# Segment attention: plain float32 products in place of three-part products, and the memory read as (sigma q1 · sigma k0) v0

### Which function is being tuned?

```python
q = (x @ Wq).reshape(Bsz, seq, H, DK).transpose(0, 2, 1, 3)      # k and v likewise
def step(carry, seg):
    mem, z = carry
    qq, kk, vv = seg
    sigma_q = jax.nn.elu(qq) + 1.0
    scores = jnp.einsum('bhsk,bhtk->bhst', qq, kk) / scale
    scores = jnp.where(causal_mask, scores, -jnp.inf)
    att_dot = jax.nn.softmax(scores, axis=-1) @ vv
    att_mem = sigma_q @ mem / (sigma_q @ z)
    sigma_k = jax.nn.elu(kk) + 1.0
    delta = vv - sigma_k @ mem / (sigma_k @ z)
    mem_new = mem + jnp.einsum('bhsk,bhsv->bhkv', sigma_k, delta)
    z_new = z + sigma_k.sum(axis=-2, keepdims=True).transpose(0, 1, 3, 2)
    att = beta * att_mem + (1.0 - beta) * att_dot
mem0 = jnp.zeros((Bsz, H, DK, DV), x.dtype)
z0 = jnp.ones((Bsz, H, DK, 1), x.dtype) / DK
```

### Which lines change?

The operands q, k, v, the probabilities and sigma are kept in float32 and no longer split; 24 products of 128 columns in each step become one plain float32 matmul each. The memory is not formed: TensorE makes sigma k0 · sigma q1 (with a column of 1/128 beside sigma k0 for z0), VectorE sums and normalizes it, TensorE turns it and multiplies it with v0. The projections keep their three parts.

```diff
-        qT = parts("qT", [P, 2, CHUNK])
-        kT = parts("kT", [P, 2, CHUNK])
-        v = parts("v", [P, CT, 256])
+        qT = sb("qT", [P, 2, CHUNK])
+        kT = sb("kT", [P, 2, CHUNK])
+        v = sb("v", [P, CT, 256])
 ...
 # gpsimd
-            pool.memset(ones[:, :], 1.0).then_inc(ones_ready, 1)
+            pool.memset(sk[:, :, :, P:P + 1], 1.0 / P).then_inc(z_ready, 1)
 ...
-                if nxt:
-                    split_sq(g + 1, (c + 1) % 2)
-                    if ahead:
-                        rest_of_weight(0, p)
-                    make_zq(g + 1)
-                if ahead:
-                    rest_of_weight(1, p)
-                    rest_of_weight(2, p)
+                if changes_weights(c, p):
+                    for i in range(3):
+                        rest_of_weight(i, p)
 ...
 # scalar, in a step
-                act.wait_ge(skt_done, g + 1)
-                act.activation(skp[0][:, :, :], r3(ad_ps[0][:, :], P), ACT.Copy).then_inc(skt_hi, 1)
                 if nxt:
                     project(g + 1, Q)
-                    project(g + 1, K, (0,))
+                    project(g + 1, K)
 ...
-                    act.activation(probT[0][:, h], s_ps[h][:, :], ACT.Copy).then_inc(pt_hi, 1)
 ...
-                    act.activation(mem[0][:, h], mem_ps[h][:, 0:256], ACT.Copy).then_inc(mem_hi, 1)
 ...
 # vector
+            def activate(gc, kind, halves=(0, 1)):
+                for j in halves:
+                    dve.wait_ge(half_ready, 4 * gc + kind + j + 1)
+                    s = sigma(kind, j)
+                    dve.scalar_tensor_tensor(out=s, in0=r3(e[:, j], P), scalar=1.0, in1=s,
+                                             op0=ALU.min, op1=ALU.add).then_inc(sig_done, 1)
+            def memory_scores(g, h):
+                dve.wait_ge(a_done, 2 * g + h + 1)
+                scores = a_ps[h][:, 0:2 * (P + 1)].rearrange("p (b t) -> p b t", b=2)
+                dve.tensor_reduce(asum[:, h, :], scores, AX.X, ALU.add).then_inc(asum_done, 1)
+                dve.wait_ge(asum_done, 2 * g + h + 1)
+                dve.reciprocal(arec[:, h, :], asum[:, h, :]).then_inc(arec_done, 1)
+                dve.wait_ge(arec_done, 2 * g + h + 1)
+                dve.tensor_tensor(an[:, h], scores[:, :, 0:P],
+                                  arec[:, h, :].unsqueeze(2).to_broadcast([P, 2, P]),
+                                  ALU.mult).then_inc(an_ready, 1)
 ...
                     dve.reciprocal(rr[:, h, :], rs[:, h, :]).then_inc(rr_done, 1)
+                    memory_scores(g, h)
 ...
-                    dve.tensor_tensor(probT[1][:, h], s_ps[h][:, :], probT[0][:, h].bitcast(F32),
-                                      ALU.subtract).then_inc(pt_ready, 1)
+                    dve.tensor_copy(probT[:, h], s_ps[h][:, :]).then_inc(pt_ready, 1)
 ...
-                    dve.tensor_tensor(mem[1][:, h], mem_ps[h][:, 0:256], mem[0][:, h].bitcast(F32),
-                                      ALU.subtract).then_inc(mem_ready, 1)
+                    dve.wait_ge(at_done, 2 * g + h + 1)
+                    dve.tensor_copy(anT[:, h], a_ps[h][:, 0:256]).then_inc(at_ready, 1)
 ...
-                    dve.reciprocal(rec[:, :], mem_ps[h][:, 256:512]).then_inc(rec_done, 1)
-                    dve.tensor_tensor(amr[:, :], mem_ps[h][:, 0:256], rec[:, :],
-                                      ALU.mult).then_inc(amr_done, 1)
 ...
 # tensor
-                        mm = mm3(pe, s_ps[h][:, tok], both(qT, slice(None), h, tok),
-                                 both(kT, slice(None), h, tok))
+                        mm = pe.matmul(s_ps[h][:, tok], qT[:, h, tok], kT[:, h, tok], start=True, stop=True)
 ...
-                        mm = pe.transpose(ad_ps[0][:, i * P:(i + 1) * P], sk[:, h, b * P:(b + 1) * P], ident[:, :])
 ...
-                        mm = pe.matmul(mem_ps[h][:, 256:512], ones_r[:, :], zq[part][:, h],
-                                       start=(part == 0), stop=(part == 1))
+                        mm = pe.matmul(a_ps[h][:, b * (P + 1):(b + 1) * (P + 1)], sq[:, h, b * P:(b + 1) * P],
+                                       sk[:, h, b, :], start=True, stop=True)
+                    mm.then_inc(a_done, 1)
 ...
-                        mm = mm3(pe, mem_ps[h][:, b * P:(b + 1) * P], both(skp, slice(None), 2 * h + b),
-                                 both(v, slice(None), 2 * b, slice(h * P, (h + 1) * P)))
+                    pe.wait_ge(an_ready, 2 * g + h + 1)
+                        mm = pe.transpose(a_ps[h][:, b * P:(b + 1) * P], an[:, h, b, :], ident[:, :])
+                    mm.then_inc(at_done, 1)
 ...
-                        mm = mm3(pe, ad_ps[h][:, tok], both(v, slice(None), t, slice(h * P, (h + 1) * P)),
-                                 both(probT, slice(None), h, tok))
+                        mm = pe.matmul(ad_ps[h][:, tok], v[:, t, h * P:(h + 1) * P], probT[:, h, tok],
+                                       start=True, stop=True)
 ...
-                        mm = mm3(pe, mem_ps[h][:, b * P:(b + 1) * P],
-                                 both(mem, slice(None), h, slice(b * P, (b + 1) * P)),
-                                 both(sqp[c % 2], slice(None), h, slice(b * P, (b + 1) * P)))
+                        mm = pe.matmul(a_ps[h][:, 256 + b * P:256 + (b + 1) * P], v[:, 2 * b, h * P:(h + 1) * P],
+                                       anT[:, h, b * P:(b + 1) * P], start=True, stop=True)
```

More of the change, by code:

```diff
@@ L211, in both @@
             return pair[0][index], pair[1][index]
-        ones = sb("ones", [P, P])
-        ones_r = sb("ones_r", [P, P], F32R)
         mask = sb("mask", [P, P])
@@ L220, in segment_attention @@
         w = {n: parts("w" + n, [P, KD, 256]) for n in "qkv"}
-        qT = parts("qT", [P, 2, CHUNK])
-        kT = parts("kT", [P, 2, CHUNK])
-        v = parts("v", [P, CT, 256])
+        qT = sb("qT", [P, 2, CHUNK])
+        kT = sb("kT", [P, 2, CHUNK])
+        v = sb("v", [P, CT, 256])
         e = sb("e", [P, 2, 256])
         sq = sb("sq", [P, 2, 256])
[L226 to L231, removed]
+        sk = sb("sk", [P, 2, 2, P + 1])
         prob = sb("prob", [P, 2, CT, P])
-        probT = parts("probT", [P, 2, CT * P])
+        probT = sb("probT", [P, 2, CT * P])
         mx = sb("mx", [P, 2, CT])
@@ L237, in segment_attention @@
         rr = sb("rr", [P, 2, CT])
-        mem = parts("mem", [P, 2, 256])
+        asum = sb("asum", [P, 2, 2])
+        arec = sb("arec", [P, 2, 2])
+        an = sb("an", [P, 2, 2, P])
+        anT = sb("anT", [P, 2, 256])
         att = sb("att", [P, 2, CHUNK])
-        rec = sb("rec", [P, 256])
-        amr = sb("amr", [P, 256])
         bank = [psum("bank0"), psum("bank1")]
         s_ps = [psum("s0"), psum("s1")]
-        mem_ps = [psum("mem0"), psum("mem1")]
+        a_ps = [psum("a0"), psum("a1")]
         ad_ps = [psum("ad0"), psum("ad1")]
@@ L252, in segment_attention @@
         next_hi = sem("next_hi")
-        ones_ready = sem("ones_ready")
+        z_ready = sem("z_ready")
         beta_step = sem("beta_step")
@@ L256, in segment_attention @@
         filled = sem("filled")
-        hi_done = sem("hi_done")
+        half_ready = sem("half_ready")
         freed = sem("freed")
         sig_done = sem("sig_done")
[L260 to L263, removed]
         s_done = sem("s_done")
@@ L270, in segment_attention @@
         pt_done = sem("pt_done")
-        pt_hi = sem("pt_hi")
         pt_ready = sem("pt_ready")
[L273 to L279, removed]
+        a_done = sem("a_done")
+        asum_done = sem("asum_done")
+        arec_done = sem("arec_done")
+        an_ready = sem("an_ready")
+        at_done = sem("at_done")
+        at_ready = sem("at_ready")
         ad_done = sem("ad_done")
@@ L282, in segment_attention @@
         am_done = sem("am_done")
-        rec_done = sem("rec_done")
-        amr_done = sem("amr_done")
         att_done = sem("att_done")
@@ L297, in fill, with at_start @@
             return 6 * chunk + kind + j
[L299 to L306, removed]
+        def at_start(g):
+            return isinstance(g, int) and g == 0
         def changes_weights(c, p):
@@ L314, in seg, with sigma @@
             return ap.rearrange("p (b s t) -> p b s t", b=2, s=2)[:, :, s, :]
+        def sigma(kind, j):
+            return r3(sq[:, j], P) if kind == Q else sk[:, j, :, 0:P]
         @block.sync
@@ L347, in _ @@
         def _(pool):
-            pool.memset(ones[:, :], 1.0).then_inc(ones_ready, 1)
-            pool.wait_ge(ones_ready, 1)
-            pool.tensor_copy(ones_r[:, :], ones[:, :]).then_inc(ones_ready, 1)
+            pool.memset(sk[:, :, :, P:P + 1], 1.0 / P).then_inc(z_ready, 1)
             def take_gate(p):
@@ L355, in take_gate, with step @@
                 pool.tensor_copy(gate_p[:, :, :], gate[:, bass.ds(2 * p, 2), :]).then_inc(gate_ready, 1)
-            def step(g, c, nxt):
+            def step(g, c):
                 if c == 0:
-                    if not (isinstance(g, int) and g == 0):
```

(144 more changed lines are left out.)

### Where does the old version spend its time?

One profiled execution on the slowest core, in us unless ns is written; L12 is line 12 of the kernel. 1 busy time (PEld: TensorE's weight loads), 2 busy tenths in 40 slices (PEclk: granted clock), 3 DMA queues, 4 the chain that ended last, 5 costly groups with the idle time before them and its releaser, 6 DMA issues. The chain is left out here.

```text
span 2146.4 us, 34006 instructions
## 1 busy us (share of the span) xinstructions
PE 1954.3 (91%) x11470; PEld 1645.5 (77%) x11470; DVE 1424.7 (66%) x3420; ACT 1006.0 (47%) x2390; POOL 571.2 (27%) x510
## 2 busy tenths in 40 slices
PE   4999999999999999979995699999999999936886
PEld 3999999999999999858884477777777777724664
DVE  6566666666666666566654567676667676664885
ACT  3454545454545454453333344444444444454763
POOL 0232323232323232200000133333333333202432
PEclk9999999999999999879997699999999999977998
DMA  4101010101010101034421200000000000020000
GB/s 178 50 21 50 20 49 20 49 20 49 20 49 20 49 20 59 20 128 158 149 89 41 81 23 20 2 20 22 2 20 2 22 20 0 1 98 1 21 25 35
DMA packets 33412, 92.25 MB, mean 43 GB/s; under 512 B 3024, under 2 KB 4688, under 8 KB 31568
## 3 DMA queue, kind: packets, MB, share of 16 engines
q1 hardware_dynamic: 33360, 91.58, 11.8%
HBM read 66.41 MB, written 25.17 MB: 43 GB/s over the span
## 5 line engine op out<-in xcount | busy, mean ns | idle before, releaser
L1307 POOL TENSOR_TENSOR head_raw<-head_raw,x_rr 128x512 f32<-128x512 f32 x128 | 133.4, 1042 | 307.5 <-DVE x_rr L1390 307.5
L1340 ACT ACTIVATE head_raw<-head_raw,x_nb 128x256 f32<-128x256 f32 x256 | 128.5, 503 | 96.1 <-DVE x_nb L1410 96.1
L48 PE MATMUL a_bank<-a_wv_hi,xT_hi 128*128 128x256 f32 x512 | 144.5, 282 | 0.0
L49 PE MATMUL a_bank<-a_wv_lo,xT_hi 128*128 128x256 f32 x512 | 142.8, 279 | 0.0
L50 PE MATMUL a_bank<-a_wv_hi,xT_lo 128*128 128x256 f32 x512 | 142.7, 279 | 0.0
L365 POOL TENSOR_TENSOR a_prob<-a_prob,a_rr 128x512 f32<-128x512 f32 x64 | 67.3, 1073 | 259.1 <-DVE a_rr L573 259.1
L1405 DVE CUSTOM_DVE_ANT_0 head_raw<-x_s,t_mask 128x256 f32<-128x256 f32 x256 | 98.5, 422 | 51.2 <-PE x_s L50 44.7
L452 ACT ACTIVATE a_e<-a_bank 128x256 f32<-128x256 f32 x128 | 49.2, 384 | 176.3 <-PE a_bank L50 173.1
L472 ACT ACTIVATE a_prob<-a_prob,a_nb 128x128 f32<-128x128 f32 x256 | 99.3, 391 | 68.9 <-DVE a_nb L566 68.9
L535 DVE TENSOR_TENSOR a_kT_lo<-a_bank,a_kT_hi 128x512 fp32r<-128x512 f32 x64 | 44.3, 692 | 128.9 <-ACT a_kT_hi L454 128.9
L454 ACT ACTIVATE a_v_hi<-a_bank 128x512 fp32r<-128x512 f32 x64 | 38.3, 598 | 174.1 <-PE a_bank L50 174.1
(11 more groups left out here) (327 smaller groups left out, 6710.0 us busy)
## 6 DMA issues: line engine op xcount, KB each, us to landing
attT<-a_att SPq DMA_DIRECT2D x32, 512.0 KB, 2.6
head_raw<-attT SPq DMA_DIRECT2D x16, 1024.0 KB, 6.8
head_raw<-in_xw SPq DMA_DIRECT2D x8, 1024.0 KB, 4.8
X<-in_x SPq DMA_DIRECT2D x4, 1024.0 KB, 8.5
raw_q<-in_wq SPq DMA_DIRECT2D x8, 512.0 KB, 3.7
raw_k<-in_wk SPq DMA_DIRECT2D x8, 512.0 KB, 4.5
raw_v<-in_wv SPq DMA_DIRECT2D x8, 512.0 KB, 5.4
X<-in_wo SPq DMA_DIRECT2D x1, 4096.0 KB, 13.6
```

Source lines behind the costliest of these rows:

```text
L48: pe.matmul(out, lh, rh, start=first, stop=False)
L49: pe.matmul(out, lh, rl, start=False, stop=False)
L1307: pool.tensor_tensor(prob[:, t], prob[:, t], rr[:, t, :].unsqueeze(2).to_broadcast([P, 2, KEYS]), ALU.mult).then_inc(p_ready, 1)
L1340: ins = act.activation(prob[:, t, h, :], prob[:, t, h, :], ACT.Exp, bias=nb[:, t, h:h + 1], scale=X_SCALE, accum_out=rs[:, t, h:h + 1])
```

### How fast was the old version?

| what | value |
|---|---|
| median of 3 runs | 2147.67 us (2145.93 to 2147.75) |
| span of the profiled execution | 2146.4 us |
| TensorE (PE) busy | 1954.3 us, 91% of the span |
| VectorE (DVE) busy | 1424.7 us, 66% |
| ScalarE (ACT) busy | 1006.0 us, 47% |
| GpSimd (POOL) busy | 571.2 us, 27% |
| mean granted clock of TensorE | 0.959 of full speed |

### Faster or slower?

New time over old: 0.9461, so faster.

The kernel after takes 2031.32 us (median of 4 runs, 2030.72 to 2031.96) against 2147.65 us (2145.93 to 2147.75): a ratio of 0.9461, 95% interval 0.945 to 0.9472, 116.3 us less.

What follows compares the result with a forecast made beforehand. TensorE was taken to bound the changed stage. Saving 2.4 us a step, 76 us over 32 steps, plus 6 us in the last step gave 2147.7 - 76 - 6, about 2065 us; 2064 us was predicted, range 2042 to 2086.

Steps and rivals of the forecast that it cites:

- the price of a plain product: Attention steps: a plain float32 product of 128 columns takes 0.25 us against 0.331 three-part, so 24 take 6.0 instead of 7.94.
- TensorE bounds the stage: Steady steps: TensorE busy 636.98 of 640 us; its savings count fully, VectorE's only where TensorE has no other work.
- Transposes and denominator: Each step on TensorE: sigma k transposes and denominator, 0.93 us, go; four transposes of the memory scores, 0.5 us, come.
- The new chain adds no wait: Steps: memory scores, sum, normalization and transposes run beside about 8 us of q and half-k projections, with no new wait.
- The last step gives 6 us: Last step, no projection to hide behind: two reciprocals of 1.75 us and the splits leave the chain, 6 us together.

### Why was the prediction wrong?

It had the mechanism and the direction right, and missed the size: 2064 us with a range of 2042 to 2086 was forecast, 2031.32 us was measured. The main cause of the gain is TensorE's price of a 128-column product, which fell from 0.331 us in three rounded passes to about 0.22 us as one plain float32 product, in a stage where TensorE is busy for 99.5% of the time or more. With only the 24 products of a step made plain, and the memory still formed, the kernel took 2057.89 us, 89.8 us of the 116.3; with three rounded passes put back for 20 of the 24 products, and nothing else, it went from 2031.32 to 2105.2 us.

The step that failed is the price of a plain product, put at 0.25 us. It came from four products in the cross attention of the kernel before, eight records (matmuls as the profile lists them, two for a plain product), from the start of the first to the start of the next series, 1779.67 - 1778.67 = 1.00 us. Two windows of the same timeline part the first record from the other seven:

```profile
1778.67 0.38 PE L1452 MATMUL x_av<-head_raw 128*128 128x128 f32 x1
```

```profile
1778.89 0.94 PE L1452 MATMUL x_av<-head_raw 128*128 128x128 f32 x7
```

The second record starts 0.22 us after the first, which stands behind a product of another shape (64 rows, 512 columns); the other seven take 1779.67 - 1778.89 = 0.78 us, 0.111 us each. In the attention steps of the kernel after, 16 records follow at (1.95 - 0.275) / 15 = 0.112 us (0.275 us is the duration of the last). So a plain product cost about 0.22 us in both places, and one long gap at the border of a short series, spread over four products, made it 0.25.

Step by step:

- *TensorE bounds the stage, so what is saved there counts in full, and VectorE's relief only where TensorE has run out of work.* Right. With about 7.6 us of VectorE work that nothing reads added to each step, 31 of the stage's 32 steps took 735.8 us together instead of 735.7; in the stage only the last step grew, by 3.9 us.
- *A plain product costs 0.25 us.* Wrong, as told above. Issuing 16 products of a step twice measured 0.217 us for each further one. The prediction's 24 x (0.331 - 0.25) = 1.9 us a step should have been 24 x (0.331 - 0.217) = 2.7; the kernel with the products alone shows 2.64. That is 0.7 us x 31, 22 of the 33 us missed.
- *Transposes and denominator: 0.93 us out, 0.5 in, 0.43 saved.* A little too small: reading the memory the other way saved 0.57 us a step, 4 us more in all. The 0.5 was an upper bound from a series of eight; the four transposes took 405.26 - 404.91 = 0.35 us.
- *The new chain adds no wait.* Right: TensorE was idle for 1.3 us of 730, and for 3.0 of 640 in the kernel before.
- *The last step gives 6 us beside its share of the steps.* Too small by about 3: it gave 11.1, where 6 and a share of 2.4 were forecast. What was missed is above all the clock: the step was priced as if TensorE ran at full clock, and in the kernel before the granted clock was 0.50 there, so that 16 of the three-part products took 10.5 us instead of the 5.3 us of 16 x 0.331; made plain, with a granted clock of 0.89, they took 4.2 us. The products and their splits are 7.9 us of the 11.1, where the price of 0.25 and the splits had 4.4; the memory read otherwise is 3.2, close to the 3.5 us of its two reciprocals. Work of VectorE, hidden in every other step, counts here: two reciprocals and two multiplications put back cost 3.9 us.
- The remaining 4 us lie in the last 70 us of the kernel, in code that is the same before and after, where the granted clock was 0.93 in the kernel after and 0.86 in the kernel before. No term of the prediction stood for them.

### What carries over to other kernels?

Price a small matmul by the records it leaves and the spacing of those records inside a series, not by the start and end of a short one, whose border can cost as much as another record. At 128 columns a plain float32 product can be cheaper than three rounded passes, beside sparing the splits; that does not carry to products of 512 columns, which the next section shows. Work taken off engines that are not the limit was worth nothing until the last step, where no other work hides it; look there separately, and read the granted clock there as well.

### What did the runs show of the hardware?

At the full granted clock (1.00, which is 2.4 GHz) a record of 128 columns follows the one before it after about 0.11 us, whether it belongs to a rounded pass (24 records in 2.63 us) or to a plain product (16 in 1.78 us); so two records against three is the whole gain. A rounded pass of 256 columns is hardly dearer: in the kernel before, the 48 passes of a projection of v start at 514.19 us and the next series at

```profile
519.85 0.22 PE L48 MATMUL a_s<-a_kT_hi,a_qT_hi 128*128 128x128 f32 x1
```

which is 0.118 us each. A three-part product of 128 columns thus pays nearly the price of one of 256. At 512 columns it turns round. The timeline of TensorE in the kernel before, in the cross attention, where two plain products of 512 columns stand between rounded ones:

```profile
1236.53 0.39 PE L50 MATMUL x_av<-x_probT_hi,t_kv_lo 128*128 128x512 f32 x1
1236.76 1.88 PE L1464 MATMUL x_bank<-head_raw 128*128 128x512 f32 x4
```

Their four records last (1.88 - 0.592) / 3 = 0.43 us from one to the next (0.592 us is the median record of that line), 0.86 us for a product, while a rounded pass of 512 columns takes 0.23 us from start to start (1236.76 - 1236.53), 0.69 us for three. So the projections of q and k, which have 512 columns, are no case for the same change by these rows; that was not run. For the projection of v, with 256 columns, no plain product stands in these rows.

The Trainium skill, "FP8 and Floating Point Precision", section "TensorE Precision Notes", says that true FP32 takes four passes through the array. By the 0.86 us against 0.23 us at 512 columns the trace agrees, a factor of 3.7; at 128 columns the measured factor is 2 (0.217 against 0.11 us), and there the measurement decides. The Trainium skill, "TensorE: Matmul & The Clock Gate", section "LDWEIGHTS (loading the stationary operand)", gives a weight load as the columns divided by 1.2 in ns, which makes an estimated 107 ns for 128 columns. The trace lists the weight loads of the plain products at 0.192 us each (the median, for the probabilities by v), overlapping, one for each record. Whether the loads set the spacing of 0.11 us at 128 columns stays open: no run here took them away.

The end of the feed-forward part, which no kernel here changed, took 68.9 us in two of the traces (the changed kernel, and three passes put back) and 72.8 to 73.7 in the other four. The windows view of that end, of the kernel before and then of the kernel after, differs in the granted clock:

```profile
2070.20:2143.00 72.80, 52.16 (x329) 35.83 (x327) 49.65 (x110) 35.90 (x52) 20.64 (x9) 0.86 0.08 29
```

```profile
1957.90:2026.80 68.90, 47.52 (x324) 34.06 (x327) 49.63 (x111) 35.85 (x52) 20.64 (x9) 0.93 0.08 31
```

Over this stretch the clock was granted at 0.93 with the three passes put back as well, and at 0.86 in each of the other three. TensorE is idle for some three tenths of it, and the clock changes between its two levels. The last eight matmuls of the kernel, of 128x512, show what a level costs: the kernel before had the lower one (1.2 GHz) for nearly all of them (0.52 from 2139.37 to 2142.90 us), the kernel after the upper one (2.4 GHz, 1.00 from 2024.78 to 2026.68 us).

```profile
2139.37 3.55 PE L2085 MATMUL f_down_ps<-g_down_t,f_q2T 128*128 128x512 bf16 x8 [1.12 <-ACT f_q2T L1927]
```

```profile
2024.78 1.90 PE L1994 MATMUL f_down_ps<-g_down_t,f_q2T 128*128 128x512 bf16 x8 [1.11 <-ACT f_q2T L1836]
```

Over the whole stretch TensorE is busy 4.6 us longer in the kernel before (52.16 against 47.52) for the same work, so the 4 us come with the clock. What decides which of the two a kernel meets stays open.
